# Four expert matrices requested from steps 65 and 67, the first tiles' copies and products placed ahead of the weightings' list, and more unread matmuls

## The chip, the cores and the metric

The kernel runs on one core of one Trainium2 chip. The metric is the device time of one execution in microseconds (us). PE is TensorE, DVE is VectorE, ACT is ScalarE, POOL is GpSimd and SP is SyncE, which computes nothing here and only issues transfers.

## The reference

```python
h = tok(x, W, gamma)                        # 8 images, 8x8 patches, 256 tokens of width 256, normalised
h = concat([cls_tok, h], axis=1)            # 8 x 257 rows = 2056 rows
h = h + attn(_layernorm(h), w_qkv, w_out, b_out)   # 16 heads of width 16, rotary on q and k, softmax
h = h + ffn(_layernorm(h), ...)
# ffn: xn = layernorm(x) * gamma + beta
#      probs = softmax((xn @ router_w.T) / 1.5);  w, idx = top_k(probs, 2)      # 8 experts
#      y_e = silu(xn @ W1[e]) @ W2[e]           # 256 -> 1024 -> 256
#      out = sum over the two chosen experts of w * y_e, plus x
```

Everything is float32. The kernel computes only the two chosen experts of each row: it sorts the rows by expert on the chip and works through 40 tiles of 128 rows.

## The kernel before

The program is one hand-written instruction stream for each engine, tied by semaphores. It has three parts.

**Setup and tokens** fill the first 40 us or so.

**Attention** runs over "steps" k = 0 to 80. Image i has its eight score steps at k = 8i to 8i+7. At a step PE computes the scores of one group of heads (`scores(n, nt)`: `s_ps` for the maxima, and the transposed `st_ps` seven steps later, LAG = 7), DVE takes the maxima (`mx`, line 1014), ACT the exponentials (`exp_scores`, line 795, called exp(nt) here), PE weighs the values (`weigh0` to `weigh3`, into `o_ps`) and DVE normalises (`normal0` to `normal3`). What follows for an image is placed by a table: `plan("stats", 23, 72, 74)` says that image i has its second LayerNorm's moments at step 23 + 8i, except that the last two images have steps 72 and 74. `stats` (DVE), `post` (POOL), `u2` (ACT) and `xnt` (PE's transposes) follow each other. From step 57 on there are no maxima for a next image to interleave with: the transposed scores alternate between `st_ps` and `s_ps`.

The two PSUM banks `m_ps0` and `m_ps1` take turns for everything else. `m_of(use)` numbers all uses in program order, an even number uses `m_ps0`; PE's `use_bank(use)` waits until all earlier uses of the same bank were read (`m_free0` or `m_free1`). Around step 64 the uses of `m_ps0` are number 80, `c_pv` (the class token's weighed values, step 62), and number 82, `xnt` of image 5 (step 66). `c_pv` is read by one DVE instruction at step 65, `om` (line 1299), which stands in DVE's list behind `mrow`, `normal3` of image 6, `pck` and the four instructions of `pick_second(0)`.

**Routing and experts.** When the last router logits are in `lgt`, DVE picks the two experts, PE computes ranks (`rank_group`), DVE builds one-hot matrices (`ohp`, `ones`, `vals`), and PE multiplies them into a list: for each of 40 tiles the 128 row numbers (`bank[2]`, 34 matmuls, `list_ready`). DVE makes the indices `gid`, and POOL gathers the rows of a tile (`gather(t)`, into `xg`). A second list of 34 matmuls (`bank[7]`, `wlist_ready`) has the weightings, which are used only when a tile's result is scaled. Then PE runs tile after tile: `turn_g` transposes the gathered rows, ACT copies them out (`xgt`), `gemm1` multiplies by `w1c` (DVE copies the tile's expert matrix there, `copy_w1`, because the expert is known only at run time), ACT applies silu, `gemm2` multiplies by `w2_sb[e]`. DVE scales, POOL adds the rows into the output.

The expert matrices `w1_sb` (8 x 1 MB) and `w2_sb` (8 x 1 MB) lie where attention's tensors were. One `w2` matrix is read at the start (EARLY), five (MID, `w2` 2 to 6) at steps 52, 56, 60, 64 and 68, and the other ten are issued by SP at step 71, when all values have been weighed (`pv_done` 32). `vv`, the values, has a block for each image.

`keep_busy(b, n)` runs n matmuls of the identity with 256 columns of a table into a bank that nobody reads: "unread matmuls". A float32 matmul has two records in the profile, so 9 of them are x18.

```python
            pe.wait_ge(eid_ready, 1)
            pe.wait_ge(w_early_in, 16 * len(EARLY))
            pe.wait_ge(w_mid_in, 16 * len(MID))
            pe.wait_ge(w_late_in, 16 * (E + MID.start))
            turn_g(0, 0)
            keep_busy(3, 2)
            gemm1(0, 0)
            turn_g(1, 1)
```

Of the kernel before, what the change touches and what calls it, by code (L numbers as in the profile page):

```python
# [9 lines left out]
ALU = mybir.AluOpType  # L10
# [8 lines left out]
NP_ = GRID * GRID  # L19
# [111 lines left out]
def vit_block(nc, x, cls_tok, tok_w, tok_gamma, w_qkv, w_out, b_out, f_gamma, f_beta, router_w, w1, w2,  # L131
# [24 lines left out]
    with ctx:  # L156
# [76 lines left out]
        qm = hi.add("qm", [P, 3, 2, KC, NP_])  # L233
        vv = hi.add("vv", [P, B, 2, HEADS, 32])
        scq = hi.add("scq", [P, NTOK])
# [63 lines left out]
        assert len(MID) == 5  # L299

# [17 lines left out]
        w_mid_in, w_late_in = sem("w_mid_in"), sem("w_late_in")  # L318
# [60 lines left out]
        plan("stats", 23, 72, 74)  # L379
        plan("post", 23, 72, 74)  # L380
# [127 lines left out]
        def _(sp):  # L508
# [433 lines left out]
        def _(dve):  # L942
# [411 lines left out]
            dve.wait_ge(ex_ready, 2)  # L1354
            step.done(dve.tensor_reduce(out=col[:, :], in_=prob[:, :, :], op=ALU.add, axis=AX.X))
            step.done(dve.reciprocal(topw[:, 0, :], col[:, :]))
            step.done(dve.tensor_tensor(out=topw[:, 1, :], in0=share[:, :], in1=topw[:, 0, :], op=ALU.mult))
            tw = topw[:, :, :].rearrange("p k t -> p (k t)")
            step.done(dve.tensor_copy(wpart[:, 0, :], tw))
            step.done(dve.tensor_tensor(out=wres[:, :], in0=tw, in1=wpart[:, 0, :], op=ALU.subtract))  # L1360
            step.done(dve.tensor_copy(wpart[:, 1, :], wres[:, :]))
            step.done(dve.tensor_tensor(out=wpart[:, 2, :], in0=wres[:, :], in1=wpart[:, 1, :], op=ALU.subtract))
            for half in halves:
                for n in range(3):
                    last = dve.tensor_tensor(out=vals[:, half, 2 + n, :], in0=ones[:, half, :], in1=b17n(wpart[:, n, half], SLOTS),
                                             op=ALU.mult)
                last.then_inc(wv_ready, 1)

# [17 lines left out]
            dve.wait_ge(w_early_in, 16 * len(EARLY))  # L1386
            dve.wait_ge(w_mid_in, 16 * len(MID))
            dve.wait_ge(w_late_in, 16 * (E + MID.start))
            copy_w1(0, 0)
            copy_w1(1, 1)  # L1390

# [23 lines left out]
        def _(pe):  # L1415
# [199 lines left out]

            def rank_group(n):
# [71 lines left out]
            for k in range(LAST):  # L1688
# [60 lines left out]
                if 3 <= k <= 5:  # L1749
                    keep_busy(2, (1, 2, 2)[k - 3])  # L1750
# [18 lines left out]
            keep_busy(3, 9)  # L1769
# [16 lines left out]
            for c in range(34):  # L1786
                if c % 17 == 0:
                    pe.wait_ge(wv_ready, c // 17 + 1)
                last = mm(bank[7][:, 0:3 * SLOTS], ohp[:, c, :], vals[:, c, 2:5, :].rearrange("p v s -> p (v s)"), c == 0, c == 33)
            last.then_inc(wlist_ready, 1)  # L1790

# [31 lines left out]
            pe.wait_ge(eid_ready, 1)  # L1823
            pe.wait_ge(w_early_in, 16 * len(EARLY))
            pe.wait_ge(w_mid_in, 16 * len(MID))
            pe.wait_ge(w_late_in, 16 * (E + MID.start))
            turn_g(0, 0)
            keep_busy(3, 2)
            gemm1(0, 0)
            turn_g(1, 1)  # L1830

# [7 lines left out]
            tile_pairs(pe, 1, SLOTS - 1, lambda t, par: tile(t, par, True))  # L1839
# [22 lines left out]
```

## Time and profile before

| | us |
|---|---|
| median of 3 runs | 612.55 |
| lowest and highest of them | 609.74, 614.82 |
| the profiled execution's own time | 612.18 |
| its span, first to last instruction | 610.4 |
| PE, DVE, ACT, POOL busy | 563.4, 301.3, 231.1, 255.2 |

The share of busy time says little: attention is a chain across the engines, the routing is a chain mostly on DVE, and the tiles are PE's alone. The granted clock of PE is a share of full speed: 1.00 is 2.4 GHz and 0.50 is 1.2 GHz; a mean between them is a stretch with both. DMA is in GB/s.

### The profile page before, as it was taken

To read this page: it belongs to the slowest core of one execution; us is meant where nothing else is said; L and a number is where in the kernel's file an instruction comes from. 1 tells how busy PE (TensorE), PEld (TensorE's weight loads), DVE (VectorE), ACT (ScalarE), POOL (GpSimd) and SP (SyncE) were. 2 spreads that over 40 slices of the span, in tenths; PEclk is the share of its full clock that TensorE was granted. 3 is DMA by queue.
4 is the path that set the end of the run, shared out by engine and by line. 5 is a ranking of instruction groups with operands and counts; after the bars stand their busy time and mean duration, and the time that the engine had idled before them with its cause. 6 is when DMAs were issued, how large, how long until landed. Compare 5 with 4: busy or idle time off the path is not lost.

```text
span 610.4 us, 12654 instructions
## 1 busy us (share of the span) xinstructions
PE 563.4 (92%) x4496; PEld 463.4 (76%) x4497; DVE 301.3 (49%) x645; ACT 231.1 (38%) x386; POOL 255.2 (42%) x349
## 2 busy tenths in 40 slices
PE   2899989999999998798789999999999999999993
PEld 1776656676766665456679999999999999999993
DVE  6477576877878877747952222222222222222210
ACT  2542364666666666533232222222222222222210
POOL 3284463365655520114113444444444444444422
PEclk9999989999999999889799999999999999999997
DMA  8600000000001023439902222122222222222221
GB/s 213 215 1 2 4 2 3 2 21 19 20 23 33 22 88 93 144 114 384 392 26 35 34 43 34 34 34 34 35 40 36 34 40 37 35 34 34 34 24 20
DMA packets 27089, 37.79 MB, mean 62 GB/s; under 512 B 2712, under 2 KB 22960, under 8 KB 27056
## 3 DMA queue, kind: packets, MB, share of 16 engines
q1 hardware_dynamic: 17136, 24.14, 12.0%
q0 software_dynamic: 7680, 10.49, 10.7%
q10 hardware_dynamic: 2240, 2.70, 1.5%
q8 instruction: 23, 0.38, 0.2%
q14 instruction: 10, 0.08, 0.0%
HBM read 27.48 MB, written 9.58 MB: 61 GB/s over the span
## 4 chain that ended last, share of the span: by engine, by line
PE 80%; DVE 7%; DMA 5%; SPq 2%; issue 2%; ACTq 1%; ACT 1%; POOL 0%; POOLq 0%; DVEq 0%
PE m_ps L1417 25%; PE s_ps L1417 22%; PE o_ps L1417 17%; PE st_ps L1417 12%; DMA w_sb<-w 4%; DVE mx L1014 4%; PE o_ps L1796 1%; DMA xin<-x 1%; SPq L562 1%; ACTq L475 1%; DVE bst L960 1%; PE m_ps L1547 1%; PE m_ps L1538 1%; PE m_ps L1634 1%; SPq L564 0%
## 5 line engine op out<-in xcount | busy, mean ns | idle before, releaser
L702 POOL DMA_INDIRECT out<-yb,s_idx x34 | 65.8, 1935 | 86.1 <-DVE yb L1379 86.1
L1014 DVE TENSOR_REDUCE mx<-s_ps 128x4 f32<-128x1024 f32 x64 | 78.1, 1221 | 42.1 <-PE s_ps L1417 42.1
L795 ACT ACTIVATE pt<-st_ps 128x1024 f32<-128x1024 f32 x60 | 61.4, 1024 | 58.8 <-PE st_ps L1417 58.8
L1417 PE MATMUL s_ps<-kr,qm 32*128 32x256 f32 x512 | 73.4, 404 | 9.2 <-DVE mx L1014 9.1
L1417 PEld LDWEIGHTS s_ps<-xgt,w1c 128*128 128x128 f32 x640 | 74.5, 192 | 2.4 <-ACT xgt L922 1.4
L1417 PEld LDWEIGHTS st_ps<-xgt,w1c 128*128 128x128 f32 x640 | 74.5, 192 | 2.4 <-ACT xgt L922 1.4
L1417 PE MATMUL st_ps<-xgt,w1c 128*128 128x128 f32 x640 | 74.8, 275 | 1.2 <-ACT xgt L922 1.2
L1417 PE MATMUL s_ps<-xgt,w1c 128*128 128x128 f32 x640 | 74.8, 275 | 1.1 <-DVE w1c L1374 1.1
L1417 PE MATMUL m_ps<-w_sb,ht 128*128 x320 | 72.4, 379 | 0.0
L1417 PE MATMUL o_ps<-w_sb,ht 128*128 x320 | 72.4, 379 | 0.0
L1417 PE MATMUL st_ps<-qm,km 32*128 32x256 f32 x480 | 68.9, 404 | 0.0
L1417 PEld LDWEIGHTS s_ps<-kr,qm 32*128 32x128 f32 x512 | 44.2, 186 | 31.3 <-DVE mx L1014 17.7
L930 ACT ACTIVATE ht<-st_ps 128x512 f32<-128x512 f32 x40 | 23.9, 597 | 108.5 <-PE st_ps L1417 108.5
L1417 PEld LDWEIGHTS o_ps<-w_sb,ht 128*128 128x128 f32 x320 | 59.3, 190 | 7.3
L1417 PEld LDWEIGHTS m_ps<-w_sb,ht 128*128 128x128 f32 x320 | 59.2, 190 | 7.2
L1374 DVE COPY w1c<-w_sb 128x1024 f32 x80 | 52.3, 697 | 24.8 <-issue 24.1
L930 ACT ACTIVATE ht<-s_ps 128x512 f32<-128x512 f32 x40 | 23.9, 598 | 106.0 <-PE s_ps L1417 106.0
L1379 DVE TENSOR_SCALAR yb<-m_ps,lwt 128x256 f32<-128x256 f32 x20 | 9.7, 484 | 101.3 <-PE m_ps L1417 101.3
L1379 DVE TENSOR_SCALAR yb<-o_ps,lwt 128x256 f32<-128x256 f32 x20 | 9.7, 484 | 94.4 <-PE o_ps L1417 94.4
L690 POOL DMA_INDIRECT xg<-xn_rows,g_idx x34 | 34.2, 1007 | 26.9 <-POOL g_idx L689 26.9
L1417 PEld LDWEIGHTS st_ps<-qm,km 32*128 32x128 f32 x480 | 41.5, 186 | 0.5 <-issue 0.4
L624 POOL TENSOR_TENSOR turned<-turned,sin 128x512 f32<-128x512 f32 x14 | 19.1, 1364 | 52.8 <-DVE kr L1005 26.6
(284 smaller groups left out, 827.2 us busy)
## 6 DMA issues: line engine op xcount, KB each, us to landing
w_sb<-w SPq DMA_DIRECT2D x16, 1024.0 KB, 8.6
out<-h SPq DMA_DIRECT2D x6, 256.0 KB, 2.3
xn_rows<-xn SPq DMA_DIRECT2D x6, 256.0 KB, 4.3
xin<-x SPq DMA_DIRECT2D x8, 128.0 KB, 4.8
xin<-x ACTq DMA_DIRECT2D x8, 128.0 KB, 6.0
wq_raw<-w_qkv SPq DMA_DIRECT2D x1, 768.0 KB, 7.2
xg<-xn_rows,g_idx POOLq DMA_INDIRECT x34, 2.8
out<-yb,s_idx POOLq DMA_INDIRECT x34, 4.1
```

Source lines behind the costliest of these rows:

```text
L475: eng.dma_start(xin[b:P:B, c0:c1, :, :, :].rearrange("p c r w q -> p c (r w q)"), x[b, c0:c1].rearrange("c (h r) w -> h c (r w)", r=PATCH) ...
L562: sp.dma_start(w1_sb[:, e, :, :], w1_v[:, e, :, :]).then_inc(w_late_in, 16)
L624: step.done(pool.tensor_tensor(out=turned[:, which, :, :], in0=turned[:, which, :, :], in1=sin[:, :].unsqueeze(1).to_broadcast([P, KC, NP_ ...
L690: pool.indirect_dma_start(xg[:, par, :], None, xn_rows[:, :], bass.IndirectOffsetOnAxis(rows, 0)).then_inc(xg_in[par], 16)
L702: pool.indirect_dma_start(out[:, :], bass.IndirectOffsetOnAxis(rows, 0), yb[:, par, :], None, compute_op=ALU.add).then_inc(y_added, 16)
L795: act.activation(pt[:, n % 4, :, :, :].rearrange("p r t q -> p (r t q)"), st_of(n)[:, :], ACT.Exp, scale=1.0 / HD ** 0.5).then_inc(exp_don ...
L930: act.activation(ht[:, par, half * 4:half * 4 + 4, :], bank[2 * par + half].rearrange("p (c q) -> p c q", c=4), ACT.Silu).then_inc(silu_do ...
L960: last = dve.bn_stats(bst[0:tile.shape[0], which, t, :], tile)
L1014: dve.tensor_reduce(out=mx[:, i % 2, :, col0:col0 + 2], in_=s_ps[:, :].rearrange("p (r t k) -> p t r k", r=2, t=2), op=ALU.max, axis=AX.X) ...
L1374: dve.tensor_copy(w1c[:, par, k, :], w1_sb[:, e, k, :]).then_inc(w1_ready, 1)
L1379: dve.tensor_scalar(yb[:, par, :], bank[5 + par][:, 0:D], lwt[:, bass.ds(t, 1)], None, ALU.mult).then_inc(y_ready, 1)
L1417: return pe.matmul(out_, lhs, rhs, start=start, stop=stop)
```

## The change

1. Three `w1` matrices that lie wholly in the values of images 0 to 6 (`FREED`) are issued by SP at step 65, after `pv_done` 28, the last `mrow` transfer and the reading of `c_pv`; `w2` 1 is issued at step 67 after the reading of `c_sel`. Step 71 issues the five other `w1` (`KEPT`) and `w2` 0.
2. DVE's `copy_w1` of tiles 0 and 1 stand ahead of the calculation of the weightings, and wait for the `w1` transfers alone. On PE the second tile's `gemm1` and the third's `turn_g` stand ahead of the weightings' list; `w2` is waited for only ahead of the first `gemm2`.
3. `stats` and `post` of image 5 are at step 62 and not at 63.
4. Unread matmuls: one more at step 4; three at step 12; two at step 64 and three at step 65, into the bank of the next use of `m_ps`, so with `use_bank`'s wait; one at step 73; ten instead of nine after `rank_group(1)`; four in the first list, between its halves.

```diff
+        FREED = [e for e in range(E) if w_start + e * W_EXPERT >= vv_at and w_start + (e + 1) * W_EXPERT <= vv_at + (B - 1) * 2 * HEADS * 32 * 4]
+        KEPT = [e for e in range(E) if e not in FREED]
+        assert len(FREED) == 3 and w_start + (E + 1) * W_EXPERT >= scq_at
...
-        plan("stats", 23, 72, 74)
-        plan("post", 23, 72, 74)
+        plan("stats", 23, 62, 72, 74)
+        plan("post", 23, 62, 72, 74)
...
+                if k == 65:
+                    sp.wait_ge(mrow_in[1], 32 * B)
+                    sp.wait_ge(pv_done, 4 * (B - 1))
+                    taken(sp, "c_pv", 0)
+                    for e in FREED:
+                        sp.dma_start(w1_sb[:, e, :, :], w1_v[:, e, :, :]).then_inc(w_freed_in, 16)
+                if k == 67:
+                    taken(sp, "c_sel", 0)
+                    sp.dma_start(w2_sb[:, 1, :, :], w2_v[:, 1, :, :]).then_inc(w2_late_in, 16)
                 if k == 71:
                     sp.wait_ge(pv_done, 4 * B)
-                    for e in range(E):
-                        sp.dma_start(w1_sb[:, e, :, :], w1_v[:, e, :, :]).then_inc(w_late_in, 16)
-                    for e in range(MID.start):
-                        sp.dma_start(w2_sb[:, e, :, :], w2_v[:, e, :, :]).then_inc(w_late_in, 16)
+                    for e in KEPT:
+                        sp.dma_start(w1_sb[:, e, :, :], w1_v[:, e, :, :]).then_inc(w1_late_in, 16)
+                    sp.dma_start(w2_sb[:, 0, :, :], w2_v[:, 0, :, :]).then_inc(w2_late_in, 16)
...
+            def keep_next(n, *use):
+
+                m, _ = use_bank(*use)
+                for _ in range(n):
+                    mm(m[:, 0:NP_], eye[:, :], tab[:, 0:NP_], True, True)
...
+                if k == 12:
+                    keep_next(3, "v", 2)
+                if k == 64:
+                    keep_next(2, "xnt", B - 3)
+                if k == 65:
+                    keep_next(3, "xnt", B - 3)
+                if k == 73:
+                    keep_busy(3, 1)
...
             keep_busy(3, 7)
             rank_group(1)
-            keep_busy(3, 9)
+            keep_busy(3, 10)
...
                     pe.wait_ge(iv_ready, c // 17 + 1)
                     pe.wait_ge(ip_ready, c // 17 + 1)
+                if c == 17:
+                    keep_busy(3, 4)
                 last = mm(bank[2][:, 0:2 * SLOTS], ohp[:, c, :], vals[:, c, 0:2, :].rearrange("p v s -> p (v s)"),
                           c == iv_order[0], c == iv_order[-1])
```

**PE, steps 64 to 66.** `s_ps<-qm,km` and `st_ps<-qm,km` are transposed scores, here nt = 57, 58 and 59; `o_ps<-pt,vv` is `weigh0` of image 7; `tab,eye` are unread matmuls. Before:

```order
L1417 MATMUL s_ps<-qm,km 128x256 [waits s_max,exp_done]
L1417 MATMUL s_ps<-qm,km 128x256 x3
L1417 MATMUL st_ps<-qm,km 128x256 [waits exp_done]
L1417 MATMUL st_ps<-qm,km 128x256 x3
L1417 MATMUL s_ps<-qm,km 128x256 [waits exp_done]
L1417 MATMUL s_ps<-qm,km 128x256 x3
L1417 MATMUL o_ps<-pt,vv 32x256 [waits m_free0,exp_done]
```

Now:

```order
L1429 MATMUL s_ps<-qm,km 128x256 [waits s_max,exp_done]
L1429 MATMUL s_ps<-qm,km 128x256 x3
L1429 MATMUL m_ps<-tab,eye 128x256 [waits m_free0]
L1429 MATMUL m_ps<-tab,eye 128x256
L1429 MATMUL st_ps<-qm,km 128x256 [waits exp_done]
L1429 MATMUL st_ps<-qm,km 128x256 x3
L1429 MATMUL m_ps<-tab,eye 128x256 [waits m_free0]
L1429 MATMUL m_ps<-tab,eye 128x256 x2
L1429 MATMUL s_ps<-qm,km 128x256 [waits exp_done]
L1429 MATMUL s_ps<-qm,km 128x256 x3
L1429 MATMUL o_ps<-pt,vv 32x256 [waits m_free0,exp_done]
```

Two groups of unread matmuls stand between the scores, and the first waits for the bank that `om` frees.

**DVE, steps 64 and 65, now** (the same rows as before, without the four of `stats` ahead of them, which are now at step 62):

```order
L1037 TENSOR_TENSOR mrow<-m_ps,scls 8x256 [waits m_free1,m_full1,dve_step]
L1053 STREAM_TRANSPOSE ot<-o_ps 128x256 [waits pv_done]
L1055 RECIPROCAL rec<-ot 128x8 [waits o_turned]
L1057 TENSOR_TENSOR oq<-ot,rec 128x8x16 [waits dve_step]
L1060 STREAM_TRANSPOSE oc<-oq 128x256 [waits dve_step]
L1043 TENSOR_TENSOR pck<-scls,mrow 8x256 [waits m_free1]
L1156 TENSOR_REDUCE second<-left 128x10
L1157 TENSOR_TENSOR tmp_135<-left,second 128x80 [waits dve_step]
L1158 TENSOR_TENSOR tmp_135<-tmp_135,tab 128x80 [waits dve_step]
L1159 TENSOR_REDUCE col<-tmp_135 128x10 [waits dve_step]
L1312 TENSOR_TENSOR om<-m_ps,tab 128x512 [waits m_full0,dve_step]
```

`om` is where it was, last of the eleven.

**PE, second half of the first list to the first product.** `st_ps<-vals,ohp` is the first list, `m_ps<-vals,ohp` the weightings', `xg` a gathered tile, `s_ps<-xgt,w1c` is `gemm1` of tile 0. Before:

```order
L1417 MATMUL st_ps<-vals,ohp 128x80 [waits ip_ready,iv_ready,oh_ready]
L1417 MATMUL st_ps<-vals,ohp 128x80 x9
L1417 MATMUL st_ps<-vals,ohp 128x80 [waits oh_ready]
L1417 MATMUL st_ps<-vals,ohp 128x80 x6
L1417 MATMUL st_ps<-tab,eye 128x256 x8
L1417 MATMUL m_ps<-vals,ohp 128x120 [waits wv_ready]
L1417 MATMUL m_ps<-vals,ohp 128x120 x16
L1417 MATMUL m_ps<-vals,ohp 128x120 [waits wv_ready]
L1417 MATMUL m_ps<-vals,ohp 128x120 x16
L1796 MATMUL o_ps<-eye,xg 128x128 [waits w_late_in,w_mid_in,xg_in0,w_early_in,eid_ready]
```

Now (the weightings' list follows after `gemm1` of tile 1 and the third `turn_g`):

```order
L1429 MATMUL st_ps<-tab,eye 128x256 [waits ip_ready,iv_ready,oh_ready]
L1429 MATMUL st_ps<-tab,eye 128x256 x3
L1429 MATMUL st_ps<-vals,ohp 128x80 x10
L1429 MATMUL st_ps<-vals,ohp 128x80 [waits oh_ready]
L1429 MATMUL st_ps<-vals,ohp 128x80 x6
L1429 MATMUL st_ps<-tab,eye 128x256 x8
L1818 MATMUL o_ps<-eye,xg 128x128 [waits xg_in0,eid_ready]
```

The four unread matmuls stand behind the wait for the second half's operands and ahead of its 17 matmuls; the wait for the weights is gone from `turn_g`.

## Rows read from the trace of the kernel before

**Rows 1.** Chain that ended last, 273.8 to 309.8 us: start, length, what

```profile
273.86 0.37 SPq L562
...
283.87 23.34 DMA w_sb<-w
...
309.80 3.82 PE s_ps L1417 x32
```

**Rows 2.** Timeline of PE, DVE, POOL and ACT, 297.7 to 309.8 us; x16 is 8 matmuls

```profile
297.72 1.29 PE L1417 MATMUL st_ps<-vals,ohp 128*128 128x80 bf16 x17 [2.34 <-DVE vals L1336]
298.81 6.14 PE L1417 MATMUL st_ps<-tab,eye 128*128 128x256 f32 x16
299.78 0.18 DVE L1352 CAST gid<-lst 128x40 int32<-128x40 f32 x1
300.44 1.25 POOL L690 DMA_INDIRECT xg<-xn_rows,gid  x1 [15.44 <-DVE gid L1352]
304.79 1.06 PE L1417 MATMUL m_ps<-vals,ohp 128*128 128x120 bf16 x17
306.41 1.07 PE L1417 MATMUL m_ps<-vals,ohp 128*128 128x120 bf16 x17 [0.57 <-DVE vals L1365]
307.45 0.41 PE L1796 MATMUL o_ps<-eye,xg 128*128 128x128 f32 x2
307.96 0.81 ACT L922 ACTIVATE xgt<-o_ps,bcol,gcol 128x128 f32<-128x128 f32 x2 [8.87 <-PE o_ps L1796]
```

**Rows 3.** DMA issues, first of 299 to 303 us, then of 307 to 330 us

```profile
xg<-xn_rows,gid POOLq DMA_INDIRECT x2, 6.0
...
xg<-xn_rows,gid POOLq DMA_INDIRECT x4, 2.7
```

**Rows 4.** Stretches: length, busy of PE, PEld, DVE, ACT, POOL; PEclk, DMA share, GB/s

```profile
82.10:85.50 3.40, 1.58 (x22) 0.94 (x26) 3.37 (x9) 3.23 (x5) 2.16 (x2) 0.97 0.00 0
85.50:88.90 3.40, 3.40 (x32) 1.61 (x32) 2.83 (x7) 1.20 (x2) 2.81 (x8) 0.53 0.01 2
...
256.00:259.40 3.40, 3.40 (x25) 1.48 (x22) 2.03 (x6) 2.60 (x5) 0.00 (x0) 0.50 0.88 267
262.80:266.20 3.40, 3.40 (x29) 1.59 (x24) 1.25 (x5) 1.02 (x1) 0.00 (x0) 0.50 0.47 158
296.90:300.30 3.40, 2.58 (x21) 2.34 (x22) 2.83 (x10) 2.16 (x3) 0.00 (x0) 0.51 1.05 399
300.30:303.70 3.40, 3.40 (x10) 2.68 (x9) 3.19 (x9) 0.00 (x0) 2.56 (x2) 0.50 1.09 357
```

**Rows 5.** Timeline of PE, DVE and ACT around steps 64 to 66

```profile
251.22 0.48 PE L1417 MATMUL st_ps<-qm,km 32*128 32x256 f32 x2
253.39 1.09 ACT L807 ACTIVATE xn<-h,rp 128x256 f32<-128x256 f32 x2 [2.85 <-POOL rp L636]
255.44 1.59 PE L1417 MATMUL s_ps<-qm,km 32*128 32x256 f32 x8 [3.08 <-ACT pt L795]
256.95 1.93 PE L1417 MATMUL o_ps<-pt,vv 128*32 128x256 f32 x16
257.04 0.69 DVE L1299 TENSOR_TENSOR om<-m_ps,tab 128x512 f32<-128x512 f32 x1
```

**Rows 6.** Timeline of DVE, 250.6 to 252 us

```profile
250.66 0.74 DVE L960 BATCH_NORM_STATS2 bst<-h 128x6 f32<-128x256 f32 x2
251.87 0.24 DVE L1130 TENSOR_REDUCE col<-lgt 128x10 f32<-128x80 f32 x1
```

**Rows 7.** Timeline of PE: 9 unread matmuls; 4 scores of step 67

```profile
288.88 4.13 PE L1417 MATMUL st_ps<-tab,eye 128*128 128x256 f32 x18
...
260.45 1.13 PE L1417 MATMUL st_ps<-qm,km 32*128 32x256 f32 x8
```

**Rows 8.** Timeline of DVE and PE behind step 12

```profile
87.41 1.23 DVE L1014 TENSOR_REDUCE mx<-s_ps 128x4 f32<-128x1024 f32 x1 [0.46 <-PE s_ps L1417]
88.98 0.48 PE L1417 MATMUL s_ps<-kr,qm 32*128 32x256 f32 x2
```

More of the change, by code:

```diff
@@ L233, in vit_block @@
         qm = hi.add("qm", [P, 3, 2, KC, NP_])
+        vv_at = hi.end
         vv = hi.add("vv", [P, B, 2, HEADS, 32])
+        scq_at = hi.end
         scq = hi.add("scq", [P, NTOK])
@@ L317, in vit_block @@
         w_early_in = sem("w_early_in")
-        w_mid_in, w_late_in = sem("w_mid_in"), sem("w_late_in")
+        w_mid_in, w_freed_in, w1_late_in, w2_late_in = sem("w_mid_in"), sem("w_freed_in"), sem("w1_late_in"), sem("w2_late_in")
         pool_step, dve_step, act_step = sem("pool_step"), sem("dve_step"), sem("act_step")
@@ L1352, in _, with copy_w1, scale_y @@
             dve.tensor_copy(gid[:, :], token).then_inc(gid_ready, 1)
+            def copy_w1(t, par):
+                wait(dve, g1_ready, 2 * t - 2)
+                e = dve.value_load(eid[0:1, bass.ds(t, 1)], min_val=0, max_val=E - 1)
+                for k in range(KC):
+                    dve.tensor_copy(w1c[:, par, k, :], w1_sb[:, e, k, :]).then_inc(w1_ready, 1)
+            def scale_y(t, par):
+                wait(dve, g2_ready, t + 1)
+                wait(dve, y_added, 16 * (t - 1))
+                dve.tensor_scalar(yb[:, par, :], bank[5 + par][:, 0:D], lwt[:, bass.ds(t, 1)], None, ALU.mult).then_inc(y_ready, 1)
+            dve.wait_ge(eid_ready, 1)
+            dve.wait_ge(tail_out, 16 * 3)
+            for n in range(2):
+                dve.wait_ge(xn_out[n], 16 * B // 2)
+                dve.wait_ge(base_out[n], 16 * B // 2)
+            dve.wait_ge(w_freed_in, 16 * len(FREED))
+            dve.wait_ge(w1_late_in, 16 * len(KEPT))
+            copy_w1(0, 0)
+            copy_w1(1, 1)
             dve.wait_ge(ex_ready, 2)
@@ L1367, in _ @@
                 last.then_inc(wv_ready, 1)
-            def copy_w1(t, par):
-                wait(dve, g1_ready, 2 * t - 2)
-                e = dve.value_load(eid[0:1, bass.ds(t, 1)], min_val=0, max_val=E - 1)
-                for k in range(KC):
-                    dve.tensor_copy(w1c[:, par, k, :], w1_sb[:, e, k, :]).then_inc(w1_ready, 1)
-            def scale_y(t, par):
-                wait(dve, g2_ready, t + 1)
-                wait(dve, y_added, 16 * (t - 1))
-                dve.tensor_scalar(yb[:, par, :], bank[5 + par][:, 0:D], lwt[:, bass.ds(t, 1)], None, ALU.mult).then_inc(y_ready, 1)
-            dve.wait_ge(eid_ready, 1)
-            dve.wait_ge(tail_out, 16 * 3)
-            for n in range(2):
-                dve.wait_ge(xn_out[n], 16 * B // 2)
-                dve.wait_ge(base_out[n], 16 * B // 2)
[L1386 to L1390, printed above, removed]
             step.done(dve.tensor_copy(idx[:, 0, :], token))
@@ L1749, in _ @@
                 if 3 <= k <= 5:
-                    keep_busy(2, (1, 2, 2)[k - 3])
+                    keep_busy(2, (1, 3, 2)[k - 3])
                 if s == 6 and has(i + 1):
@@ L1785, in _ @@
             keep_busy(3, 8)
[L1786 to L1790, printed above, removed]
             def turn_g(t, par):
@@ L1821, in expert @@
                 return pe.value_load(eid[0:1, bass.ds(t, 1)], min_val=0, max_val=E - 1)
[L1823 to L1830, printed above, removed]
             def tile(t, par, more):
@@ L1837, in tile @@
                 gemm2(t - 1, 1 - par, e_before)
-            tile_pairs(pe, 1, SLOTS - 1, lambda t, par: tile(t, par, True))
+            pe.wait_ge(eid_ready, 1)
+            turn_g(0, 0)
+            keep_busy(3, 2)
+            gemm1(0, 0)
+            turn_g(1, 1)
+            e_first = expert(0)
+            gemm1(1, 1)
+            turn_g(2, 0)
+            for c in range(34):
+                if c % 17 == 0:
+                    pe.wait_ge(wv_ready, c // 17 + 1)
+                last = mm(bank[7][:, 0:3 * SLOTS], ohp[:, c, :], vals[:, c, 2:5, :].rearrange("p v s -> p (v s)"), c == 0, c == 33)
+            last.then_inc(wlist_ready, 1)
+            pe.wait_ge(w_early_in, 16 * len(EARLY))
+            pe.wait_ge(w_mid_in, 16 * len(MID))
+            pe.wait_ge(w2_late_in, 16 * MID.start)
+            gemm2(0, 0, e_first)
+            tile(2, 0, True)
+            tile_pairs(pe, 3, SLOTS - 1, lambda t, par: tile(t, par, True))
             e_before, e_last = expert(SLOTS - 2), expert(SLOTS - 1)
```

## The prediction

> **What bounds the kernel now.** I read four views. The chain of waits first, at the hand-over from attention to the tiles: SP issues the last ten matrices from 273.86 us, and a piece of 23.34 us is the weights' transfer alone; only when it ends can DVE copy the first `w1c`, and gemm1 of tile 0 starts at 309.80 [rows 1]. Behind that point PE is never idle until the end, so a microsecond won or lost up to the first tile's product is one of the total. Second, the timeline of that stretch, for what is late next when the transfer is not: the first list's second half ends at 299.01, `gid` at 299.96, the gather is issued at 300.44, and PE turns the rows only at 307.45 [rows 2]. Third, the stretches, for PE's clock: it was at its lower level, 1.2 GHz, in 85.5 to 88.9, 256.0 to 259.4, 262.8 to 266.2 and 296.9 to 303.7 us [rows 4]. Fourth, the timeline of steps 64 to 66, where PE sat idle for 3.08 us until ACT's exponential [rows 5]. From 255.44 to 273.8 PE ran without a gap, and the end of its last weighing there starts the routing chain, so a delay at step 64 is passed on in full.
>
> The sum is made against the profiled execution, 612.18 us (span 610.4); the median of the three runs is 0.37 above it, and the three lie 5 us apart, so I take the two for equal. About 1% (6.1 us) is what a measurement of this kernel tells from no change.
>
> **The transfers (part 1 of the change).** Before, 10 matrices are on the way from 273.86; now 6, which are 6.3 MB, and about 1.2 MB of stores go with them. The ten took 33.3 us with those stores, 2.9 us a matrix; so six take some 20 us, and end at about 294 plus the delay of step 71. The first list is not there before 299. The wait for the weights is gone with more than 5 us to spare, and hides nothing more. The four early matrices wait for `om` (256.8) and for `c_sel`'s copy, 4 x 2.6 us at most, in a time in which the transfer engines are idle from 266 on. What is queued behind them on SP: the stores of `base` and `xn` of image 5, some 5 to 8 us later; their readers (DVE's residual and ACT's u2 of image 7, some 20 us after `om`) come after that. Cost nothing; if that cover were gone, it would be the 1 to 2 us by which a store passes 280.
>
> **The gate to the first product (part 2).** From the end of the first list: 0.95 to `gid`, 0.48 to the gather's issue [rows 2], its landing, and 1.4 from PE's turn at 307.45 to the end of ACT's two copies at 308.77 and on to the product. The landing took 6.0 us for the two gathers that ran beside the weights and 2.7 for the next four, without them [rows 3]. I take 2.7: the queues are empty by then. That gives gemm1 of tile 0 at list end + 5.5 = 304.5, against 309.80: **5.3 us** is all that can be won here. DVE's two copies and their register loads, 2.5 us a tile after `gid`, are inside it. The eight unread matmuls after the list take 3.7 us at full clock, and are inside the 4.1 before the turn; with PE's lower clock, as before (6.14 us [rows 2]), they are not, and cost 1.8.
>
> On the gathers the Trainium skill (DMA: Bandwidth & Descriptors, Issuing engines are not separate DMA queues) says that transfers started by the scalar, sync or gpsimd engine all run on the same 16 engines and interleave. By that rule 6.0 us is the weights' doing and the term stands; if 6.0 belonged to the first gathers themselves, the sum would be 3.3 us higher. The trace has no first gather without weights beside it, so it only leans to the rule.
>
> **The four unread matmuls in the list (part 4).** They stand behind the wait for the second half's operands, which came at 297.6 [rows 2]; nothing hides them. Nine took 4.13 us at full clock, so one takes 0.46 [rows 7], and twice that, 0.92, at the lower level: 1.8 to 3.7 us. Before, the clock was low from 296.9 to 303.7 [rows 4], and now PE has some microseconds more of work there; I take **2.8**, half way: low at first, full by the end. So gemm1 of tile 0 would be at 307.3: gain 2.4 or 2.5; I take **-2.4**, and the range is -3.5 (all at full clock) to +0.2 (all low, with the 1.8 above).
>
> **The weightings' list (part 2).** It ran in the shadow of the transfer. Now its 34 matmuls stand between gemm1 of tile 1 and gemm2 of tile 0, in PE's row: 1.06 + 1.07 [rows 2], **+2.1**. Its operands are late by 3.6 us of DVE copies, and are ready some 4 us before PE comes to them. Behind the list DVE needs 3.2 us to copy `w1c` of tile 2, under gemm2 of tile 0, which is 3.5: a margin of 0.3, to be paid above it.
>
> **Steps 62 to 66 (parts 3 and 4).** Before, the moments of image 5 were DVE's last work ahead of step 64, ACT's u2 at 253.39 came 2.85 us after ACT was free and held exp(57) until it was done, and PE waited for that until 255.44 [rows 5]. With `stats` a step earlier u2 has its operands at 249.5, exp(57) can run at 252.4, and this stall goes. What is late next is `om`: the first two unread matmuls need the bank that it frees, and PE's queue stands behind them, scores 58 and 59 included. DVE worked without a gap from 250.66 to the end of `om` at 257.73; without `stats` in between (250.66 to 251.87, of which about 1.0 is won [rows 6]) `om` ends at 256.75. So PE goes on at 256.8 and not at 255.44: +1.4. Then, ahead of the scores that before came at 255.44, stand 5 unread matmuls, 5 x 0.46 = 2.3 [rows 7], and the scores 58, which before ran ahead of the stall at 251.22 [rows 5]: +1.06. Together 4.7 at full clock. In the low stretch 256.0 to 259.4 before lost 1.5 (scores 1.59 and weighing 1.93 [rows 5], of which 0.5 and 0.9 are the clock's, 0.1 for the transposes behind); now PE works at the lower clock from 256.8 to 259.4 and loses 1.3. That makes 4.5. The second low stretch, 262.8 to 266.2, cost 1.7 before. Now PE comes to that time out of a row of fillers and scores, which it did not before, and I take it that this fall doesn't come: **+2.8**. If it does, 4.5; if the first doesn't come either, 1.5.
>
> **Step 12.** PE was idle for 1.8 us there and then ran from 85.5 to 88.9 at 0.53 of its clock [rows 4]. Three fillers are 1.4 us and fit ahead of that. The next maximum waited 0.46 us for PE at 87.41, and the scores after it came at 88.98 [rows 8]. At full clock the maximum starts at 86.95 and ends at 88.15, where the scores can follow: **-0.8**; bounds 0 and -1.7 (half of the stretch). The matmuls at steps 4 and 73 and the tenth after the ranks fall in PE's gaps (the last in the 0.8 us between the nine fillers' end at 293.0 [rows 7] and the list's first operands at 293.8): nothing. If one of them were not covered it would be 0.46.
>
> **The sum**: -0.8 + 2.8 - 2.4 + 2.1 = +1.7, so 613.9 us. The gain of the transfers is real, and three additions to PE's row eat it.
>
> **Rivals.**
> (a) *The wait at step 64 doesn't bite*, because the bank is free in time, or the fillers only fill PE's idle time. Then PE's next common point is the transposes of image 5, which need `om`: 256.8 instead of 258.82, -2.0 instead of +2.8: -0.8 - 2.0 - 2.4 + 2.1 = -3.1, 609.1 us. For it: before, PE was idle there anyway [rows 5]. Against: the order shows the wait ahead of scores 58, and `om` is DVE's last of eleven.
> (b) *The clock pays for it*: no low stretch at 256 and 262.8, and the four in the list at full clock: -0.8 + 1.5 - 3.5 + 2.1 = -0.7, 611.5 us. For it: four low stretches before, each behind a gap of PE. Against: PE's gap at step 64 gets longer, from 3.1 to 4.5 us.
> (c) *Slower.* One mechanism: PE's lower clock at both places where fillers stand on the path. It comes when PE's gaps ahead of them (4.5 us at step 64, 2.3 ahead of the list's second half) let the clock fall, as both did before [rows 4]. Then 4.5 at step 66, +0.2 at the gate, +2.1, and 0 at step 12 if the fall comes there too: +6.8, 619.0 us. It decides from a clock of 0.5 in both; with one of them it is +3 to +5, 615 to 617.
> (d) *The transfer still ends last* at the gate. It would have to end after 307 against 294 plus 2.8: only if the six ran at half the rate. Then the gain is 2.4 less: 616.3.
>
> **How the numbers follow.** My forecast (612.5 to 615.5) 0.38; (a) 0.14; (b) 0.18; (c) in full 0.08, in half 0.18; (d) 0.04. The range leaves out the far half of (a) and the far half of (c): 608.8 to 618.5. Faster by over 1% is below 606.4, which needs (a) and (b) together: 0.04. Slower by over 1% is above 618.7: 0.08. Within: 0.88.
>
> **What would show it.** Of the changed kernel's profile: the weights land before `gid`; gather to landing 2.7 us at the first; at step 64 PE's idle time, some 4.5 us, ends on DVE `om` (or on a semaphore of it), and `weigh0` of image 7 starts at about 261 to 262 and not at 256.95; four fillers (x8) between the list's halves take 1.8 to 3.7 us; gemm1 of tile 0 starts at 309 to 311. I am wrong if PE goes on at 253 to 254 after step 64, or if gemm1 of tile 0 is before 307.

## The result and the profile after

| us | before | after |
|---|---|---|
| median, 22 runs of each, taken together | 614.08 | 618.93 |
| lowest and highest | 609.74, 620.86 | 615.94, 624.53 |
| the profiled execution, its mean granted clock | 612.18, 0.981 | 622.21, 0.973 |

The ratio is 1.0098, 95% interval 1.0073 to 1.0123: slower, on the edge of what I had called 1%. The ratios, here and below, leave out executions that took over 1.5% longer than the fastest of their kernel, the medians don't; without its three the kernel before is at 613.45. The forecast was 613.9, in a range up to 618.5; the time is 0.4 above the range. The profiled execution of after lies 3.3 above its median and that of before 1.9 below its own, so the two traces are 10 us apart where the medians are 4.85 apart. The stages below are the traces'; what each costs as a rule is taken from the medians of the experiments.

| stage, in the traces | before | after | difference | forecast |
|---|---|---|---|---|
| start to PE's `st_ps<-r_turn,oq` (step 4) | 56.00 | 53.97 | -2.0 | none |
| from there to the last `m_ps<-eye,mx` (step 63) | 194.9 | 194.0 | -0.9 | -0.8 |
| from there to the end of the last weighing | 22.8 | 35.05 | +12.2 | +2.8 |
| from there to gemm1 of tile 0 | 36.07 | 34.84 | -1.2 | -2.4 |
| from there to gemm1 of tile 2 | 12.55 | 14.42 | +1.9 | +2.1 |

The end of the last weighing is taken at the start of the matmul behind it (273.73 and 283.03). The 2.0 at the start isn't the change's: a kernel without it, in experiment 8, has that row at 53.94 too. One line is far off. The timeline of PE after, from step 64 on, answers to [rows 5]:

```profile
253.67 2.08 PE L1429 MATMUL m_ps<-tab,eye 128*128 128x256 f32 x4 [4.25 <-DVE om L1312]
255.68 2.08 PE L1429 MATMUL st_ps<-qm,km 32*128 32x256 f32 x8
257.68 2.93 PE L1429 MATMUL m_ps<-tab,eye 128*128 128x256 f32 x6
260.54 2.08 PE L1429 MATMUL s_ps<-qm,km 32*128 32x256 f32 x8
262.55 1.94 PE L1429 MATMUL o_ps<-pt,vv 128*32 128x256 f32 x16
```

PE waits 4.25 us for `om`, then everything takes twice its time. Stretches of after, columns as in [rows 4]:

```profile
250.00:253.40 3.40, 0.00 (x0) 0.00 (x0) 3.10 (x10) 0.49 (x1) 0.00 (x0) 0.87 0.25 61
253.40:262.00 8.60, 8.33 (x26) 5.39 (x26) 0.22 (x1) 2.00 (x3) 0.00 (x0) 0.50 1.05 403
262.00:270.00 8.00, 8.00 (x45) 5.34 (x42) 0.94 (x3) 2.95 (x4) 0.00 (x0) 0.50 0.26 99
270.00:276.50 6.50, 6.50 (x38) 3.27 (x40) 2.80 (x10) 1.21 (x3) 0.00 (x0) 0.51 0.83 246
276.50:283.00 6.50, 6.50 (x58) 3.77 (x58) 2.58 (x7) 3.14 (x4) 2.33 (x8) 1.00 0.35 120
303.00:307.00 4.00, 0.94 (x17) 0.71 (x18) 3.93 (x6) 1.27 (x4) 0.00 (x0) 1.00 0.26 91
307.00:310.70 3.70, 3.67 (x14) 2.80 (x15) 0.92 (x3) 1.39 (x2) 0.00 (x0) 0.54 0.00 0
```

For 23 us, 253.67 to 276.4, PE is busy without a gap and at 1.2 GHz. Before, it was there for 3.4 us twice [rows 4]. The last row also shows the transfer engines idle: the weights have landed before `gid`. PE's timeline at the gate answers to [rows 2] and to the last row of [rows 1]:

```profile
307.03 3.65 PE L1429 MATMUL st_ps<-tab,eye 128*128 128x256 f32 x8 [2.34 <-DVE vals L1349]
310.49 0.80 PE L1429 MATMUL st_ps<-vals,ohp 128*128 128x80 bf16 x17
...
316.51 0.41 PE L1818 MATMUL o_ps<-eye,xg 128*128 128x128 f32 x2 [1.69 <-DMA xg<-xn_rows,gid]
...
317.87 3.84 PE L1429 MATMUL s_ps<-xgt,w1c 128*128 128x128 f32 x32
...
326.99 1.95 PE L1429 MATMUL m_ps<-vals,ohp 128*128 128x120 bf16 x34
```

And the chain there:

```profile
312.05 0.20 DVE gid L1365
312.25 0.30 issue
312.55 3.83 DMA xg<-xn_rows,gid
```

The chain no longer goes through `w_sb`. The four unread matmuls take 3.46 us up to the list's 17, at the lower clock (0.54); the 17 then take 0.80 us and not 1.29, and the eight unread matmuls behind them 3.69 and not 6.14, since the clock is back. The gather lands in 3.83. The weightings' list takes 1.95 us in PE's row.

### The profile page after: what moved, and what is told of

It reads as the page before. It is cut to its first block, busy times and chain, and to the rows that moved or that the text cites. A ratio compares the mean times of both kernels' runs of the same rounds, so it can differ in the third digit from the quotient of the medians.

```text
span 620.4 us, 12716 instructions
## 1 busy us (share of the span) xinstructions
PE 575.3 (93%) x4526; PEld 470.9 (76%) x4527; DVE 302.9 (49%) x645; ACT 231.2 (37%) x386; POOL 255.1 (41%) x349
## 3 DMA queue, kind: packets, MB, share of 16 engines
q0 software_dynamic: 7680, 10.49, 10.7%
## 4 chain that ended last, share of the span: by engine, by line
PE 81%; DVE 11%; issue 2%; ACT 2%; ACTq 1%; DMA 1%; POOL 1%; POOLq 0%; SPq 0%; DVEq 0%
PE m_ps L1429 26%; PE s_ps L1429 22%; PE o_ps L1429 16%; PE st_ps L1429 13%; DVE mx L1027 3%; PE o_ps L1818 1%; ACTq L480 1%; ACT xt L753 1%; PE m_ps L1652 1%; DVE bst L973 1%; DMA xg<-xn_rows,gid 1%; PE m_ps L1559 1%; PE m_ps L1550 1%; DVE ot L1053 0%; DVE turned L1017 0%
```

## The experiments

Each was timed together with the kernel before, whose median was 613.20 with the first four, 613.40 with the next four and 613.19 with the last. The kernel before was at 614.08 beside after, so medians of different groups compare to about 1 us at best. The interval of a ratio is 0.25 to 0.43% to each side, 1.5 to 2.7 us: a difference below 2 us between two experiments isn't clear of noise by itself, and is said here with what the traces show beside it. Where it isn't said otherwise, an edit is against the kernel after.

**1. No unread matmuls at steps 64 and 65.**

```diff
-                if k == 64:
-                    keep_next(2, "xnt", B - 3)
-                if k == 65:
-                    keep_next(3, "xnt", B - 3)
```

> The changed kernel without the two and three unread matmuls at steps 64 and 65, and so without their wait for the bank that om frees; all else as changed. Theory A (the wait for om makes PE's gap of 4.25 us, and the lower clock that follows it comes from that gap): PE's gap falls to about 1 us, the stretch from the last mrow transposes to the end of the last weighing shrinks from 35.1 to 20 to 22 us at a clock above 0.9, and the time is 607 to 610. Theory B (the lower clock comes from the weights' transfers, which since the change run at 410 GB/s just then): the stretch stays over 30 us at a clock near 0.66, time 614 or more. Theory C (the time of the fillers themselves): the stretch loses only their 5 us at the lower clock, 30 us, time 614.

Measured: 610.83 (12 runs), ratio to before 0.9962 (0.9927 to 0.9996). The last weighing's stage is 22.0 us, as theory A has it; the time is 0.8 above its range. PE's gap at step 64 is short, and ACT ends it, not `om`:

```profile
250.62 1.13 PE L1429 MATMUL s_ps<-qm,km 32*128 32x256 f32 x8 [1.10 <-ACT pt L808]
```

So 8.1 of the 618.93 come from these five matmuls and their wait, where full clock would have made 2.3 of the matmuls.

**2. The same five, in a bank that is free by then** (that of the scores of step 65), ahead of those scores: no wait for `om`.

```diff
+                if k == 65:
+                    pe.wait_ge(exp_done, 57)
+                    keep_busy(3, 5)
...
-                    keep_next(2, "xnt", B - 3)
...
-                    keep_next(3, "xnt", B - 3)
```

> As e1, but the five unread matmuls are back, ahead of the scores of step 65 and into the bank of those scores, which only needs exp(56), done by then. So the same filler time without the wait for om. Theory A: no gap over 1 us, the stretch 21 to 24 us at a clock above 0.9, time 608 to 611, within 2 us of e1. Theory B: over 30 us as in e1. Theory C: the fillers cost what they cost in the changed kernel, the stretch near 30 us and 4 to 5 us above e1.

Measured: 609.33 (12 runs), 0.9945 (0.9920 to 0.9970). PE's timeline and the stretch behind it:

```profile
249.38 2.43 PE L1429 MATMUL st_ps<-tab,eye 128*128 128x256 f32 x10
251.73 0.48 PE L1429 MATMUL st_ps<-qm,km 32*128 32x256 f32 x2
...
252.82 1.07 PE L1429 MATMUL o_ps<-pt,vv 128*32 128x256 f32 x16
```

```profile
252.00:256.00 4.00, 4.00 (x52) 2.94 (x48) 2.48 (x8) 3.07 (x5) 0.00 (x0) 1.00 0.86 297
```

The same work costs 9.6 us less than after: PE has no gap ahead, and the clock stays up until 259. It is 1.5 less than without the five, on the edge of the noise; in the traces the stage is 21.2 us against 22.0, and the clock is low in 259 to 263 against 256 to 264. The transfers are as early as in after (share 0.86 here, then 1.02), and the clock is full beside them, so they are not what lowers it.

**3. The wait alone,** without matmuls behind it.

```diff
                 if k == 64:
-                    keep_next(2, "xnt", B - 3)
+                    use_bank("xnt", B - 3)
-                if k == 65:
-                    keep_next(3, "xnt", B - 3)
```

> As e1, but PE still waits at step 64 for the bank that om frees, with no unread matmul behind it. Theory A: the gap of about 4.3 us is there, the clock falls behind it, the stretch is 28 to 33 us, time 614 to 617. Theory C: the wait alone is hidden in the gap that was there before (3.1 us): the stretch 22 to 24 us, time 610 to 611.

Measured: 613.53 (12 runs), 1.0024 (0.9993 to 1.0054), 2.7 more than without the wait. PE's timeline:

```profile
253.33 0.79 PE L1429 MATMUL st_ps<-qm,km 32*128 32x256 f32 x2 [4.28 <-DVE om L1312]
...
255.37 1.94 PE L1429 MATMUL o_ps<-pt,vv 128*32 128x256 f32 x16
...
258.70 1.13 PE L1429 MATMUL st_ps<-qm,km 32*128 32x256 f32 x8
```

The gap is as long as in after, and the clock is back at 257.5; it falls once more, from 260.9 to 264.2. The stage is 24.4 us: neither theory's time was hit, 613.53 lies between the two. Wait alone +2.7, matmuls alone -1.5, both together +8.1: the sum isn't 1.2, since behind the gap the matmuls run at the lower clock. Their own time there, 5 x 0.92 = 4.6 (an estimate, twice that of [rows 7]), is most or all of what lies between this run and after, 5.4 by the medians and 4.5 by the ratios. Only in executions with a long low stretch is it much more: in the traces, with 23 us of it in after, the stages lie 10.7 apart.

**4. No unread matmuls in the first list.**

```diff
-                if c == 17:
-                    keep_busy(3, 4)
```

> The changed kernel without the four unread matmuls between the halves of the first list. If they are on the path as they stand: the end of that list comes 1.8 to 3.7 us earlier after its second half's operands, gemm1 of tile 0 starts 31.5 to 33 us after the last weighing and not 34.8, time 615.5 to 617. Rival (they raise the clock for what follows and pay for themselves): the eight fillers after the list run at the lower clock, 6 us instead of 3.7, the first product starts no earlier, time 618 to 620.

Measured: 618.14 (12 runs), 1.0073 (1.0038 to 1.0108). In its trace the gate takes 32.3 us against 34.8, as expected, but the last weighing's stage 31.65 against 35.05, with the same code up to there. The stretches behind `om`:

```profile
253.60:265.50 11.90, 11.82 (x48) 7.06 (x48) 0.90 (x4) 3.44 (x5) 0.00 (x0) 0.50 0.93 355
265.60:269.00 3.40, 3.40 (x33) 2.96 (x35) 0.40 (x3) 1.67 (x3) 0.00 (x0) 1.00 0.00 0
```

Here the clock is low for 12 us and, from 269.0 on, 3.4 more, against after's 23 in one. Its executions lie from 613.71, at a mean clock of 0.983, to 622.96 at 0.969: how long the clock stays low differs from one execution to the next, and hides a 1 to 3 us term. It had to be taken out of the way first, as in the next. After's profiled execution is not the usual one either: its mean clock is 0.973, and 10 of the 22 have 0.982 or 0.983. Over 616 us a mean of 0.982 is 22 us at half the clock, where the traced one has 33 (an estimate from the means), so in those 10 the stretch behind `om` should be more like this experiment's.

**5. Both: the five in the free bank, none in the list.** Edits 2 and 4.

> e2 (the five unread matmuls of steps 64 and 65 in a bank that is free) without the four unread matmuls inside the first list. In e4 the way from the last weighing to gemm1 of tile 0 fell from 34.8 to 32.3 us. If the four cost the same here: that way 32 to 33 us, time 606 to 608. Rival (they pay for themselves by the clock when the rest is undisturbed): 609 to 610, within 0.5 us of e2.

Measured: 605.86 (12 runs), 0.9891 (0.9852 to 0.9930), some 1.1% faster than before and 2% faster than after. Against edit 2 alone it is 3.5 less. The traces part that: 2.5 is the gate's, 32.4 us against 34.9, the same 2.5 as in experiment 4, and 1.6 the last weighing's stage, 19.6 against 21.2, where the code is the same and only experiment 2's execution has a low stretch at 259 to 263 (0.6 goes the other way ahead of step 4). So the four matmuls cost 2.5. POOL's and PE's timeline at the gate, from the list's second half at 292.14 on:

```profile
294.69 1.25 POOL L703 DMA_INDIRECT xg<-xn_rows,gid  x1 [15.28 <-DVE gid L1365]
```

```profile
293.23 6.15 PE L1429 MATMUL st_ps<-tab,eye 128*128 128x256 f32 x16
299.22 0.38 PE L1815 MATMUL o_ps<-eye,xg 128*128 128x128 f32 x2
...
300.56 3.84 PE L1429 MATMUL s_ps<-xgt,w1c 128*128 128x128 f32 x32
```

PE's timeline in experiment 2, with the four:

```profile
293.21 3.47 PE L1429 MATMUL st_ps<-tab,eye 128*128 128x256 f32 x8 [2.34 <-DVE vals L1349]
...
296.47 0.99 PE L1429 MATMUL st_ps<-vals,ohp 128*128 128x80 bf16 x17
297.29 3.69 PE L1429 MATMUL st_ps<-tab,eye 128*128 128x256 f32 x16
...
302.74 0.41 PE L1817 MATMUL o_ps<-eye,xg 128*128 128x128 f32 x2 [1.76 <-DMA xg<-xn_rows,gid]
```

With the four the clock does come back for what follows: the eight unread matmuls behind the list take 3.69 us and not 6.15. But little of that is gained, for PE then waits 1.76 us for the gather; of 3.47 us about 1.0 is given back.

**6. The weightings' list put back** ahead of the copies and of gemm1, on DVE and PE, against experiment 5.

```diff
...
             keep_busy(3, 8)
+            for c in range(34):
...
+            last.then_inc(wlist_ready, 1)
...
             gemm1(1, 1)
             turn_g(2, 0)
-            for c in range(34):
```

> e5_best with the weightings' calculation and their list back in their old place, ahead of the copies and of gemm1 of tile 0, on DVE and PE. Theory: DVE then makes the copies 6.5 us later, gemm1 of tile 0 starts some 4 to 5 us later, and 2 us of list are off the way behind it: 2 to 3 us above e5_best, 609 to 611. Rival (the order hardly matters, since the gather ends last anyway): within 1 us of e5_best.

Measured: 606.91 (12 runs), 0.9912 (0.9878 to 0.9946): 1.05 more than experiment 5. PE's timeline:

```profile
299.92 1.06 PE L1429 MATMUL m_ps<-vals,ohp 128*128 128x120 bf16 x17
301.83 1.07 PE L1429 MATMUL m_ps<-vals,ohp 128*128 128x120 bf16 x17 [0.85 <-DVE vals L1378]
302.73 0.39 PE L1820 MATMUL o_ps<-eye,xg 128*128 128x128 f32 x2
```

From the list's second half to gemm1 of tile 0 it takes 11.1 us, and 8.4 in experiment 5; of these 2.7 the list further down gives back 1.9. That leaves 0.8 in the traces; 1.05 in the medians is inside the noise. It is the rival that came nearer, not the 2 to 3 us expected.

**7. All the late matrices at step 71 again,** against experiment 5; the waits stay apart.

```diff
-                if k == 65:
...
-                if k == 67:
...
+                    for e in range(E):
+                        sp.dma_start(w1_sb[:, e, :, :], ...).then_inc(w_freed_in if e in FREED else w1_late_in, 16)
```

> e5_best with no early read: all eight w1 and two w2 matrices are issued at step 71 again, w1 first; the waits stay apart (copies for w1 only, gemm2 for w2). Theory from the sizes: the eight w1 land some 27 us after their issue, 1 to 2 us behind gid, and the first gathers run beside the rest and land in 6 us and not in 2.7 to 3.8: gemm1 of tile 0 2 to 3.5 us later, 609 to 611. Rival (the reordering alone removes the wait, the early reads are worth nothing): within 0.7 us of e5_best.

Measured: 609.96 (12 runs), 0.9973 (0.9938 to 1.0009), 4.1 more. POOL's and PE's timeline:

```profile
296.97 1.55 POOL L695 DMA_INDIRECT xg<-xn_rows,gid  x1 [16.55 <-DMA out<-h]
```

```profile
302.82 0.41 PE L1807 MATMUL o_ps<-eye,xg 128*128 128x128 f32 x2 [3.69 <-DMA xg<-xn_rows,gid]
...
304.18 5.28 PE L1421 MATMUL s_ps<-xgt,w1c 128*128 128x128 f32 x32
```

The early reads are worth it, though not by the weights themselves, for which nothing waits: the gather waits for attention's stores that share the engines with the weights (issued 2.1 us after `gid`, not 0.5), lands 5.7 us later and not 4.0, and behind PE's longer gap the clock is low, which makes gemm1 5.28 instead of 3.84.

**8. The five behind the wait, in the kernel before;** all else as before.

```diff
+                if k == 64:
+                    keep_next(2, "xnt", B - 3)
+                if k == 65:
+                    keep_next(3, "xnt", B - 3)
```

> The kernel before with one edit: the two and three unread matmuls at steps 64 and 65 with their wait for the bank that om frees. If the wait and fillers together carry the loss: PE waits 5 us or more on om, the stretch from the last mrow transposes to the end of the last weighing is 31 to 37 us instead of 23, and the time is 8 to 12 us above the kernel before, 621 to 625. Less than 5 us above would mean that it needs something else of the change, such as the transfers that now run just then.

Measured: 619.34 (12 runs), 1.0101 (1.0062 to 1.0139). This piece alone makes the kernel before as slow as after: 5.9 us above it, less than the 8 to 12 expected, the stage 32.75 us as expected. PE's timeline and a stretch:

```profile
254.85 2.07 PE L1417 MATMUL m_ps<-tab,eye 128*128 128x256 f32 x4 [5.45 <-DVE om L1299]
256.85 2.08 PE L1417 MATMUL st_ps<-qm,km 32*128 32x256 f32 x8
258.86 2.93 PE L1417 MATMUL m_ps<-tab,eye 128*128 128x256 f32 x6
```

```profile
256.00:260.00 4.00, 4.00 (x14) 2.35 (x13) 0.00 (x0) 1.02 (x2) 0.00 (x0) 0.50 0.23 77
```

The clock is low with the transfer engines at a share of 0.23. It stays so from 254.8 to 266.5, 12 us, as in experiment 4. The gap is 5.45 us and not 4.25, since `stats` of image 5 is at step 63 here and `om` comes later. It is also the kernel whose step-4 row stands at 53.94.

**9. The five together at step 64,** behind the same wait, and the scores side by side after them.

```diff
                 if k == 64:
-                    keep_next(2, "xnt", B - 3)
-                if k == 65:
-                    keep_next(3, "xnt", B - 3)
+                    keep_next(5, "xnt", B - 3)
```

> The changed kernel with its five unread matmuls all at step 64, behind the same wait for om; none at step 65, so the scores of steps 65 and 66 follow each other and run side by side as in e3. If the low clock hangs on the gap alone and fillers in any place only stretch it: the clock stays low some 20 us as in the changed kernel, the stretch to the end of the last weighing 31 to 35 us, time 616 to 619. If it hangs on the order behind the gap (a filler, a few scores, a filler, and scores one after the other instead of side by side): the clock returns 3 to 7 us after the gap, the stretch is 26 to 28 us, time 614 to 616.

Measured: 616.44 (12 runs), 1.0061 (1.0033 to 1.0089), 2.5 less than after. PE's timeline:

```profile
253.64 4.63 PE L1429 MATMUL m_ps<-tab,eye 128*128 128x256 f32 x10 [4.28 <-DVE om L1312]
258.20 0.77 PE L1429 MATMUL st_ps<-qm,km 32*128 32x256 f32 x2
...
258.79 0.40 PE L1429 MATMUL st_ps<-qm,km 32*128 32x256 f32 x2
...
259.57 1.07 PE L1429 MATMUL o_ps<-pt,vv 128*32 128x256 f32 x16
```

The clock is back in the middle of the scores, at 258.8. It falls again near 266 to 269. The gap, the number of matmuls and the wait are those of after; only their order differs, and with it the first low stretch is 5 us, against 23 in after and 12 in experiments 4 and 8, which have the same order as after. The stage, 28.06 us, and the 5 us are what was expected if the order counts; the time, 616.44, lies in the other theory's range, and 2.5 us is only just clear of the noise. All 12 executions have a mean clock of 0.980 to 0.984, after's 22 have 0.972 to 0.983. So the order counts in this trace; how much of it is the execution's, one trace doesn't say.

**10. No unread matmuls at step 12,** against experiment 5.

```diff
-                if k == 12:
-                    keep_next(3, "v", 2)
```

> e5_best without the three unread matmuls of step 12. If they hold the clock as the prediction's step has it: behind step 12 one stretch at the lower clock comes back in most executions, 0.5 to 1 us on the total. Rival: within 0.3 us of e5_best, no lower clock.

Measured: 606.67 (6 runs), 0.9899 (0.9858 to 0.9940), 0.8 more than experiment 5 and inside its spread. The trace shows 1.00 without them, behind the same gap of 1.8 us as in the kernel before; the stretch of this kernel:

```profile
84.00:88.00 4.00, 3.32 (x44) 1.91 (x37) 3.01 (x6) 1.70 (x2) 3.40 (x9) 1.00 0.03 6
```

Experiment 8, without them too, has no low stretch there either, so it is something that an execution without them has or hasn't: one trace of three. None of the traces with them has it, which leaves open whether they keep it away.

**11. `stats` and `post` of image 5 back at step 63,** against experiment 5.

```diff
-        plan("stats", 23, 62, 72, 74)
-        plan("post", 23, 62, 72, 74)
+        plan("stats", 23, 72, 74)
+        plan("post", 23, 72, 74)
```

> e5_best with stats and post of image 5 back at step 63. ACT's u2 of image 5 then holds exp(57) again and om comes 1 us later; the five fillers lie in PE's wait for it. Theory: the transposes of image 5 wait for om, 1 us later, and the clock holds: 0.5 to 1.5 us above e5_best, 606.5 to 607.5. Rival: PE's stall comes back with the lower clock behind it, 2 us or more above.

Measured: 605.92 (6 runs), 0.9899 (0.9856 to 0.9943). Nothing against experiment 5 that could be told from noise; 0.5 to 1.5 was expected, and its lower end isn't excluded. Part 3 of the change has no measured worth here, where PE doesn't stand and wait for `om`. Where it does, it counts: the gap is 5.45 us in experiment 8, without part 3, and 4.25 in after.

**12. Five instead of eight unread matmuls after the list,** against experiment 5.

```diff
-            keep_busy(3, 8)
+            keep_busy(3, 5)
```

> e5_best with five unread matmuls behind the first list and not eight. In e5_best the eight ran at the lower clock, 6.15 us, and ended 1.4 us after the first gather could have landed (2.7 to 3.1 us from its issue). Theory: PE turns the first tile at 3 us after the gather's issue, 1 to 1.5 us earlier from the list's end: 604.5 to 605.5. Rival: PE then waits for the gather with the clock down and gemm1 of tile 0 runs at the lower clock, 1 to 2 us more: 606 to 607.

Measured: 607.08 (10 runs), 0.9902 (0.9870 to 0.9934), 1.2 more, in another group and inside the noise. PE's timeline:

```profile
299.99 0.66 PE L1815 MATMUL o_ps<-eye,xg 128*128 128x128 f32 x2 [2.28 <-DMA xg<-xn_rows,gid]
300.44 1.91 PE L1429 MATMUL st_ps<-tab,eye 128*128 128x256 f32 x4
302.15 4.28 PE L1429 MATMUL s_ps<-xgt,w1c 128*128 128x128 f32 x32
```

With five, PE idles for 2.28 us and starts gemm1 at the lower clock. From the list's second half to gemm1 of tile 0 the trace has 9.0 us, and 8.4 with eight, and gemm1 takes 0.4 longer. By the traces eight are the better number, although they outlast the gather; the times don't decide it.

## Why the prediction was wrong, point by point

**The base.** The forecast was +1.7 on 612.18, the one profiled execution, "I take the two for equal". The kernel before has a median of 614.08, so 1.9 of the 5.0 us between 613.9 and 618.93 is the base, and 3.1 is the sum. On 614.08 the same sum gives 615.8, and its range ends above 618.93.

**The transfers and the gate's bound: right.** The weights land before `gid`, nothing waits for them, and what is late next is the gather, as forecast. The first gather lands in 3.83 us in after's chain and 4.0 in experiment 5 (2.7 forecast), and in 5.7 beside the weights in experiment 7 (6.6 in the kernel before, whose 6.0 in [rows 3] is the median of two). So the weights explain 1.7 us or more of the 6.0, and not all 3.3 above 2.7. The rest isn't simply that of a first gather: in experiment 6, where DVE's copies of `w1c` come only 6 us after its issue and not 0.9 us, the first gather lands in 3.0 us. Whether the copies slow it was not tested. That the stores ahead of the gather would be hurried as well was not in the prediction; it is 1.6 of the 4.1 us that the early reads are worth. On the first gathers the rule of the Trainium skill (DMA: Bandwidth & Descriptors, Issuing engines are not separate DMA queues), that transfers from all issuing engines run on the same 16 and interleave, now has its test: the same first gather is quicker by 1.7 us when SP's stream is over (experiment 5 against 7). The trace agrees.

**The four in the list: right, and the gather mis-sized.** I took 2.8, half way. From its operands to its end the list's second half takes 1.29 us before and 4.26 after, so they delay it by 3.0: they take 3.46 themselves, and the 17 matmuls behind them are 0.5 quicker. With 0.2 more there and 1.1 more for the gather, for which I had taken the 2.7 of later gathers, the gate is at -1.2 instead of -2.4. Up to gemm1 of tile 0 they cost 2.5 (traces of experiments 4 and 5). The rival in which unread matmuls pay for themselves by the clock had half of it: the clock comes back, but what it saves behind the list is mostly spent waiting for the gather.

**The weightings' list: right.** 1.95 in PE's row, +1.9 for the stage, against +2.1. The move is a net gain of 0.8 in the traces and 1.05 in the medians, inside the noise (experiment 6).

**Step 12: the right number for the wrong reason.** The traces differ by -0.9, -0.8 was forecast, but the stage is 194.0 us without the three matmuls too (experiments 8 and 10). That the number fits is luck: what I costed was one execution's fall of the clock. The rows of after are these, PE's and DVE's, to set beside [rows 8]:

```profile
81.27 1.49 PE L1429 MATMUL m_ps<-tab,eye 128*128 128x256 f32 x6
```

```profile
87.26 1.23 DVE L1027 TENSOR_REDUCE mx<-s_ps 128x4 f32<-128x1024 f32 x1 [0.92 <-PE s_ps L1429]
```

The maximum behind step 12 waits for PE all the same, 0.92 us, at full clock.

**Steps 62 to 66: the step that failed.** The mechanism was forecast: the bank wait takes the place of ACT's stall, PE stands 4.5 us (4.25 measured), `om` ends it, and five matmuls and the scores stand behind. Two of its terms on the clock failed in size: "PE works at the lower clock from 256.8 to 259.4 and loses 1.3", and "I take it that this fall doesn't come". PE worked at half the clock from 253.7 to 276.4. Of the 22.83 us that PE was busy there (8.33 + 8.00 + 6.50), half, 11.4, is what the clock took, against 1.3 in the sum; 2.8 + 10.1 = 12.9, and the trace has 12.2. As a rule the step is smaller, since after's profiled execution is one of its long ones. The five matmuls and their wait are 8.1 in the medians by experiment 1, 5.9 by experiment 8 in the kernel before; experiment 1's stage is 0.9 below before's, so the whole step is some +7.2 (an estimate from these two), where +2.8 was forecast. I had taken the length of the low stretches from the kernel before, 3.4 us each, as if it belonged to the place. The length differs from execution to execution, and seems to differ with what PE runs behind the gap (experiments 3, 9). Rival (c) named the place and the sign, but priced the fall at 4.5 at most, with the same length. That its 619.0 is 0.1 from the measured median is luck: at the gate it had +0.2 where the traces have -1.2, at this step +4.5 where they have +12.2, and its base was 1.9 low.

**Rivals.** (a) and (b) fell: PE went on at `om`, and the clock got worse. (b)'s thought, that unread matmuls keep the clock up, fits where PE has no gap ahead of them (experiment 2: 1.5 us gained, on the edge of the noise); behind the gap at `om` they are only more work at half speed. (d) fell with the transfers.

**What is shown and what stays open.** Shown: the loss is the five matmuls behind the wait, alone (8) and taken out (1); not their work by itself (2), not the transfers (2 and 8), and the wait by itself is 2.7 of the 8.1 (3). With the order changed the first low stretch was shorter in the one trace of it, and the time 2.5 less (9). Open is why the clock can stay down for so long in after. In it, scores of 32 rows run one group after the other, for 2 us each, between full-height matmuls; in experiment 9 two groups run side by side. Whether that is the reason was not measured. Also open is why the length varies between executions of the same code (after: 23 us in one stretch; experiment 4: 12 and 3.4 in two).

## What to carry to other kernels

A filler matmul should not need a semaphore that its neighbours don't need: put it where PE has no gap ahead, in a bank that nobody reads; behind a gap on the path it cost its time at half the clock here. When a wait on PE is traded for another, give the fall of the clock a wide range, up to everything that PE runs until its row changes, and not the length of the low stretches in the old trace. Sum against the median of many executions, not against one. And take out the piece that loses before judging the pieces that win: three good parts here (early reads 4.1; the list's move 1.05 and the fillers in a free bank 1.5, neither clear of noise alone) make a kernel 1.1% faster than the one before, and stood hidden behind two bad ones (8.1 and 2.5).

## What the runs showed of the hardware that was not expected

- Behind gaps of the same length (4.25 to 4.28 us) PE worked at the lower clock for 4 us (wait alone) and 5 us (five matmuls in one row), or for 12 and for 23 us in two executions (the same matmuls and scores alternating; 12 once more behind a gap of 5.45 us), with PE busy all the time.
- The same code had a low stretch in one execution and none in another (the kernel before's code at step 12; the code that experiments 2 and 5 share, at 259 to 263), so one trace's low stretch is no term of a sum by itself.
- A gather of 128 rows landed in 2.7 to 4.0 us with the transfer engines free (after and experiment 5: the first in 3.8 and 4.0, later ones in 2.7 to 3.1; experiment 6: the first in 3.0, the second in 3.8). Beside a stream of 1 MB matrices the first took 5.7 (experiment 7) and 6.6 (the kernel before), and in experiment 7 the stores ahead of it were late as well.
